# Moving the product of two tables from the middle of a step to the end of the step before it

## The chip, the cores and the metric

The kernel runs on one core of a Trainium2 chip. The metric is the time of one execution on the device, in microseconds (us). The engines are TensorE (PE, with its weight loads as PEld), VectorE (DVE), ScalarE (ACT), GpSimd (POOL) and SyncE (SP), which issues the transfers. Each runs its own list of instructions in order; they wait for each other by semaphores.

## The reference

The input x has 64 batches of 64 channels, each a row of 1024 numbers. Every channel is convolved with a kernel that is made from the parameters of a state space model, and masked by a length; the rows then pass through 64 low-rank experts with a gate over the 16 best, and the result is added to x. Cut to what matters:

```python
# conditioning: a long convolution with a generated kernel, per channel h
A = -exp(log_A_real) + 1j * A_imag            # (64 channels, 64 modes)
dtA = A * exp(log_dt)[:, None]
K = 2 * einsum('hn,hnl->hl', Cc * (exp(dtA) - 1) / A, exp(dtA[:, :, None] * arange(1024))).real
y = causal_convolution(u * mask, K) + u * mask * D;  y = y * mask

# experts: rows n = 4096, d = 1024, 64 experts of rank 16
scores = y @ Wr.T
gates = softmax(top_k(scores, 16))            # scattered into G, zero elsewhere
h = einsum('nd,krd->nkr', y, A_ffn)
out = x + 2.0 * einsum('nkr,kdr->nd', h * G[:, :, None], B_ffn)
```

## The kernel before, in words

A tile is 2 channels of 64 batches, so 128 rows of 1024 numbers; there are 32 tiles, and one step for each. A row is cut into 8 chunks of 128 positions. Within a chunk the convolution is a product with a Toeplitz matrix; what earlier chunks leave behind is carried in a state `z` of 128 numbers per row, moved from chunk to chunk. All large products are made in two parts: each operand is split in a high part (rounded, written by ACT) and a low part (the rest, written by DVE), and PE multiplies high by high, high by low and low by high.

Steps are staged. Step t makes the expert products of tile t, the convolution of tile t + 1, the tables of tile t + 2 out of sines and decays, and the sines and decays themselves of tile t + 3. The tables of the state model for a tile come about like this:

1. `theta` (ACT, L299 on) writes angles into `args`, four activations.
2. `arguments` (DVE, L467) takes whole turns off `args`; it uses the tile `turned` as scratch.
3. `sines` (ACT, L306) turns `args` into `turned`; `decays` (ACT, L310) writes `decay`, two activations. They use different function tables of ACT, so a table load stands ahead of each.
4. `make_powers` (DVE, L474) multiplies `turned` by `decay` into `powers`. It is one instruction of 128 x 520 elements and waits for both.
5. `out_factors` (DVE, L482) makes `out_raw` of `powers`, and `turn_in` (PE, L839) transposes `powers`.
6. The kernel row is made by `kernel_row` (PE, L846), copied by `copy_k` (ACT, L329), completed by `add_skip` (DVE, L503), and spread by a transfer of SP (`load_near`, L212) into the Toeplitz matrix `t_lo`.

The order on each engine is written out by hand, in a function `step` for each, a loop over t = 2 to 28 with some steps before and behind it written out singly (`first_step` is step 0). The order on ACT in a step ends like this, and it decides when the tables of t + 3 are there:

```python
                    copy_k(t + 2)
                if table:
                    sines(t + 3)
                    if not last_table:
                        theta(t + 4)
                    decays(t + 3)
```

`copy_k(t + 2)` waits for PE's `kernel_row(t + 2)`, which stands behind the first half of the last product (`down_low(0)`); only the second half and `feed(t + 2)`, the first product of the next states, come behind it on PE. `last_table` is the step t = 28.

DVE's step: it makes the states of tile t + 1 (`first_states`, `states`), with `gate(t)` in between, which reads the scores and finds the best 16 experts; then `gates_of` and `gate_part` for three parts of the expert products (`hg`), which PE waits for in `turn_hg` (L946): four transposes after the second part, four after the third. Then it makes low parts, `make_powers` and `out_factors`, more low parts, and at the end of the step the two additions `add_rows(t, 0)` and `add_rows(t, 1)` (L740), each of which waits for a half of PE's last product. `add_rows(t, 1)` releases the output stores of SP, and behind these the loads of x for the next step. `first_states(t + 1)` of the next step waits for `feed`.

Of the kernel before, what the change touches and what calls it, by code (L numbers as in the profile page):

```python
# [50 lines left out]
def build(nc, xt, x, length, parameters, a_t, b_t, wr_t, out):  # L51
# [4 lines left out]
    with ExitStack() as ctx:  # L56
# [377 lines left out]
        def _(dve):  # L434
# [39 lines left out]
            def make_powers(t):  # L474
                dve.wait_ge(s_sine, t + 1)
                dve.wait_ge(s_decay, HT * t + HT)
                if isinstance(t, int) and 0 < t <= EXACT:
                    dve.wait_ge(s_inhi, t)
                dve.tensor_tensor(out=powers[:, :, :, :], in0=turned[:, :, :, :],
                                  in1=decay[:, :, :].unsqueeze(2).to_broadcast([P, HT, 2, W]), op=ALU.mult).then_inc(s_powers, 1)  # L480
# [18 lines left out]
            def low_in(t):  # L499
                dve.wait_ge(s_inhi, t + 1)  # L500
                dve.tensor_tensor(out=in_lo[:, :, :], in0=in_ps, in1=in_hi[:, :, :].bitcast(F32), op=ALU.subtract).then_inc(s_inlo, 1)

            def add_skip(t):  # L503
                dve.wait_ge(s_kcopy, t + 1)
                at_zero = k_sb[0:1, :, PAD]
                dve.tensor_tensor(out=at_zero, in0=at_zero, in1=skip[:, bass.ds(HT * t, HT)], op=ALU.add).then_inc(s_kdone, 1)
# [11 lines left out]
            def first_states(t):  # L518
                if isinstance(t, int) and 0 < t <= EXACT:

                    dve.wait_ge(s_conv, HT * t)
                for i in range(HT):
                    dve.wait_ge(s_fed, HT * t + i + 1)
                    dve.tensor_copy(z[:, 0, i, :], conv_ps[i][:, 0:B]).then_inc(s_first, 1)
                dve.wait_ge(s_first, HT * t + HT)

            def states(t, chunks):


                n, moves = HT * t, FED - 1  # L530
                for c in chunks:
                    for i in range(HT):
                        if c > 1 and i == 0:
                            dve.wait_ge(s_state, moves * n + HT * (c - 1))
                        dve.scalar_tensor_tensor(out=part[:, i, :], in0=z[:, c - 1, i, :], scalar=step_own[:, bass.ds(n + i, 1)],  # L535
                                                 in1=conv_ps[i][:, c * B:(c + 1) * B], op0=ALU.mult, op1=ALU.add).then_inc(s_part, 1)
                    dve.stream_shuffle(swapped[:, :, :], z[:, c - 1, :, :], SWAP).then_inc(s_swap, 1)  # L537
                    dve.wait_ge(s_part, moves * n + HT * c)
                    for i in range(HT):
                        if i == 0:  # L540
                            dve.wait_ge(s_swap, moves * t + c)
                        dve.scalar_tensor_tensor(out=z[:, c, i, :], in0=swapped[:, i, :], scalar=step_other[:, bass.ds(n + i, 1)],  # L542
                                                 in1=part[:, i, :], op0=ALU.mult, op1=ALU.add).then_inc(s_state, 1)
# [150 lines left out]
            def gate(t):  # L694

                dve.wait_ge(s_up, 3 * t + 1)
                dve.tensor_copy(score_sb[:, :], scores).then_inc(s_router, 1)
                dve.max(out=top_a[:, :], in_=scores).then_inc(s_router, 1)
                dve.wait_ge(s_router, 6 * t + 2)
                dve.tensor_scalar(neg_max[:, :], top_a[:, 0:1], -1.0, None, ALU.mult).then_inc(s_negmax, 1)  # L700
                dve.match_replace(out=rest_a[:, :], in_to_replace=top_a[:, :], in_values=score_sb[:, :], imm_value=NEG).then_inc(s_router, 1)
                dve.wait_ge(s_router, 6 * t + 3)
                dve.sem_inc(s_passed, 1)
                dve.max(out=top_b[:, :], in_=rest_a[:, :]).then_inc(s_router, 1)
                dve.wait_ge(s_router, 6 * t + 4)
                dve.sem_inc(s_passed, 1)
                dve.match_replace(out=rest_b[:, :], in_to_replace=top_b[:, :], in_values=rest_a[:, :], imm_value=NEG).then_inc(s_rest, 1)

            def gates_of(t):
                dve.wait_ge(s_exp, 2 * t + 2)  # L710
                dve.scalar_tensor_tensor(out=gates[:, :], in0=exp_all[:, :], scalar=1.0, in1=exp_rest[:, :], op0=ALU.mult,
                                         op1=ALU.subtract, accum_out=gate_sum[:, 0:1]).then_inc(s_router, 1)
                dve.wait_ge(s_router, 6 * t + 5)

            def sum_gates():
                dve.tensor_scalar(gate_sum[:, 1:2], gate_sum[:, 0:1], 1.0 / SCALING, None, ALU.mult).then_inc(s_router, 1)

            def gate_part(t, n):
                psum, c0, _, width = H_PARTS[n]
                k0, k1 = c0 // R, (c0 + width) // R  # L720
                if n:
                    dve.wait_ge(s_up, 3 * t + n + 1)
                dve.tensor_tensor(out=hg[:, c0:c0 + width].rearrange("p (e r) -> p e r", r=R),
                                  in0=psum[:, 0:width].rearrange("p (e r) -> p e r", r=R),
                                  in1=gates[:, k0:k1].unsqueeze(2).to_broadcast([P, k1 - k0, R]), op=ALU.mult).then_inc(s_hg, 1)
# [14 lines left out]
            def add_rows(t, half):  # L740
                columns = slice(half * HALF, (half + 1) * HALF)
                dve.wait_ge(s_down, 2 * t + half + 1)
                dve.scalar_tensor_tensor(out=x_in[:, columns], in0=out_ps[:, half, :], scalar=gate_scale[:, :],  # L743
                                         in1=x_in[:, columns], op0=ALU.mult, op1=ALU.add).then_inc(s_o, 1)

            def first_step():
                gate(0)
                gates_of(0)
                gate_part(0, 0)
                gate_part(0, 1)  # L750
                sum_gates()
                first_states(1)
                add_skip(1)
                states(1, range(1, 3))
                gate_part(0, 2)
                states(1, range(3, 5))
                low_gated(0, 0)
                low_gated(0, 1)
                states(1, range(5, FED))
                arguments(2)  # L760
                make_powers(2)
                out_factors(2)
                for i in range(HT):
                    mask_y(1, i)
                low_in(2)
                low_out(2)
                low_x(2)
                scale_of(0)
                add_rows(0, 0)
                arguments(3)  # L770
                add_skip(2)
                add_rows(0, 1)

            def step(t, conv=True, prep=True, table=True, weights=()):
                if conv:
                    first_states(t + 1)
                    states(t + 1, range(1, MIDDLE))
                gate(t)
                if conv:
                    states(t + 1, range(MIDDLE, FED))  # L780
                gates_of(t)
                gate_part(t, 0)
                gate_part(t, 1)
                if conv:
                    low_near(t + 1)
                    low_z(t + 1)
                sum_gates()
                gate_part(t, 2)
                if prep:
                    make_powers(t + 2)  # L790
                    out_factors(t + 2)
                low_gated(t, 0)
                low_gated(t, 1)
                if conv:
                    for i in range(HT):
                        mask_y(t + 1, i)
                if prep:
                    low_out(t + 2)
                    low_in(t + 2)
                for i in weights[:4]:  # L800
                    low_weights(i)
                if conv:
                    for i in range(HT):
                        low_y(t + 1, i)
                if prep:
                    low_x(t + 2)
                for i in weights[4:]:
                    low_weights(i)
                if table:
                    arguments(t + 3)  # L810
                scale_of(t)
                add_rows(t, 0)
                if prep:
                    add_skip(t + 2)
                add_rows(t, 1)

            first_step()
            step(1, weights=LATE)
            with dve.Fori(LOOP, END) as t:
                step(t)  # L820
# [270 lines left out]
```

## Time and profile before

| | |
|---|---|
| time, median of 3 runs | 952.23 us (950.55 to 952.45) |
| time of the profiled execution | 952.23 us |
| its span | 950.4 us |
| PE busy | 924.9 us (97%) |
| PEld busy | 819.2 us (86%) |
| DVE busy | 701.0 us (74%) |
| ACT busy | 393.0 us (41%) |
| mean granted clock of PE | 0.996 |

The span is the time between the first and the last instruction that the profiler saw. Busy times count an engine's own instructions. PE's matmuls are pipelined, so that a row's duration is longer than its distance to the next row; the weight loads (PEld) run ahead of the matmuls and beside them, and the first of a group waits for the data. In the rows below, a row of a timeline has the start and the duration in us, the engine, the line, the operation, what it writes and reads, its shape and how many such instructions are merged; in brackets stands the idle time of the engine ahead of it and who ended it. A row of the windows has the stretch, its length, the busy time of each engine with its number of instructions, the granted clock of PE (1.00 is 2.4 GHz), the share of the DMA engines and GB/s.

### The profile page before, as it was taken

To read this page: it belongs to the slowest core of one execution; us is meant where nothing else is said; L and a number is where in the kernel's file an instruction comes from. 1 tells how busy PE (TensorE), PEld (TensorE's weight loads), DVE (VectorE), ACT (ScalarE), POOL (GpSimd) and SP (SyncE) were. 2 spreads that over 40 slices of the span, in tenths; PEclk is the share of its full clock that TensorE was granted. 3 is DMA by queue.
4 is the path that set the end of the run, shared out by engine and by line. 5 is a ranking of instruction groups with operands and counts; after the bars stand their busy time and mean duration, and the time that the engine had idled before them with its cause. 6 is when DMAs were issued, how large, how long until landed. Compare 5 with 4: busy or idle time off the path is not lost.

```text
span 950.4 us, 15672 instructions
## 1 busy us (share of the span) xinstructions
PE 924.9 (97%) x4772; PEld 819.2 (86%) x4772; DVE 701.0 (74%) x2443; ACT 393.0 (41%) x685; POOL 2.0 (0%) x12
## 2 busy tenths in 40 slices
PE   4899999999999999999999999999999999999998
PEld 2567888899998899998899998889999889999887
DVE  7678977787777788777778777778877778877642
ACT  4655344334344434344434434443534443443210
POOL 0000000000000000000000000000000000000000
PEclk9999999999999999999999999999999999999999
DMA  6713232222332222332222333222233222233211
GB/s 220 227 28 73 53 81 50 56 64 56 72 72 50 48 68 50 72 72 51 49 66 52 68 72 70 51 48 69 50 72 72 50 48 67 50 72 72 34 40 45
DMA packets 27983, 63.60 MB, mean 67 GB/s; under 512 B 5184, under 2 KB 13504, under 8 KB 27968
## 3 DMA queue, kind: packets, MB, share of 16 engines
q1 hardware_dynamic: 27696, 63.29, 30.0%
q8 instruction: 7, 0.11, 0.0%
q10 hardware_dynamic: 272, 0.13, 0.0%
q14 instruction: 8, 0.07, 0.0%
HBM read 42.43 MB, written 16.78 MB: 62 GB/s over the span
## 4 chain that ended last, share of the span: by engine, by line
PE 93%; DVE 4%; DMA 1%; ACT 1%; issue 0%; ACTq 0%; SPq 0%; DVEq 0%
PE out_ps L926 23%; PE h_ps L926 18%; PE out_ps L930 12%; PE h_ps L930 9%; PE turn_ps L926 7%; PE turn_ps L930 4%; PE turn_ps L948 3%; PE h_ps L935 2%; PE conv_ps L881 1%; PE conv_ps L880 1%; PE conv_ps L879 1%; PE conv_ps L863 1%; PE conv_ps L890 1%; PE conv_ps L891 1%; PE conv_ps L864 1%; PE conv_ps L862 1%
## 5 line engine op out<-in xcount | busy, mean ns | idle before, releaser
L926 PE MATMUL out_ps<-b_hi,g_hi 128*128 128x512 f32 x512 | 203.3, 397 | 0.2 <-ACT g_hi L401 0.2
L926 PE MATMUL out_ps<-b_lo,g_hi 128*128 128x512 f32 x512 | 201.1, 393 | 0.0
L743 DVE SCALAR_TENSOR_TENSOR x_in<-out_ps,gate_scale,x_in 128x512 f32<-128x512 f32 x64 | 48.0, 750 | 160.5 <-PE out_ps L930 160.4
L926 PE MATMUL h_ps<-a_hi,y_hi 128*128 128x384 f32 x480 | 163.3, 340 | 0.0
L926 PE MATMUL h_ps<-a_lo,y_hi 128*128 128x384 f32 x480 | 161.6, 337 | 0.0
L930 PE MATMUL out_ps<-b_hi,g_lo 128*128 128x512 f32 x512 | 127.3, 391 | 0.0
L930 PEld LDWEIGHTS out_ps<-b_hi,g_lo 128*128 128x128 f32 x512 | 96.1, 188 | 21.2
L926 PEld LDWEIGHTS out_ps<-b_hi,g_hi 128*128 128x128 f32 x512 | 96.3, 188 | 19.4 <-ACT g_hi L401 0.5
L926 PEld LDWEIGHTS out_ps<-b_lo,g_hi 128*128 128x128 f32 x512 | 96.3, 188 | 19.2
L542 DVE SCALAR_TENSOR_TENSOR z<-swapped,step_other,part 128x64 f32<-128x64 f32 x384 | 92.4, 282 | 11.4
L535 DVE SCALAR_TENSOR_TENSOR part<-z,step_own,conv_ps 128x64 f32<-128x64 f32 x384 | 90.4, 277 | 8.6
L930 PE MATMUL h_ps<-a_hi,y_lo 128*128 128x384 f32 x480 | 94.4, 338 | 0.0
L926 PEld LDWEIGHTS h_ps<-a_lo,y_hi 128*128 128x128 f32 x480 | 90.1, 188 | 0.0
L926 PEld LDWEIGHTS h_ps<-a_hi,y_hi 128*128 128x128 f32 x480 | 90.0, 187 | 0.0
L930 PEld LDWEIGHTS h_ps<-a_hi,y_lo 128*128 128x128 f32 x480 | 85.3, 188 | 0.0
L401 ACT ACTIVATE g_hi<-turn_ps 128x512 fp32r<-128x512 f32 x64 | 38.3, 601 | 113.2 <-PE turn_ps L948 113.2
L335 ACT ACTIVATE k_sb<-h_ps 1x256 f32<-1x256 f32 x31 | 11.7, 376 | 148.7 <-PE h_ps L850 144.4
L926 PE MATMUL turn_ps<-a_hi,y_hi 128*128 128x320 f32 x240 | 71.0, 309 | 1.7 <-DVE a_lo L571 1.7
L926 PE MATMUL turn_ps<-a_lo,y_hi 128*128 128x320 f32 x240 | 70.8, 309 | 0.0
L343 ACT ACTIVATE z_hi<-z 128x896 fp32r<-128x896 f32 x30 | 28.6, 954 | 87.0 <-DVE z L542 87.0
L391 ACT ACTIVATE exp_all<-score_sb,neg_max 128x64 f32<-128x64 f32 x32 | 11.2, 348 | 116.8 <-DVE neg_max L700 116.8
L537 DVE STREAM_SHUFFLE swapped<-z 128x128 f32<-128x128 f32 x192 | 57.0, 297 | 0.0
(198 smaller groups left out, 1504.9 us busy)
## 6 DMA issues: line engine op xcount, KB each, us to landing
xt_in<-in_xt SPq DMA_DIRECT2D x32, 512.0 KB, 3.3
x_in<-in_x SPq DMA_DIRECT2D x64, 256.0 KB, 3.7
out<-x_in SPq DMA_DIRECT2D x62, 256.0 KB, 4.3
b_in<-in_b_t SPq DMA_DIRECT2D x8, 512.0 KB, 8.5
a_in<-in_a_t SPq DMA_DIRECT2D x8, 512.0 KB, 7.6
t_lo<-k_sb SPq DMA_DIRECT2D x64, 64.0 KB, 5.5
out<-x_in SPq DMA_DIRECT2D x4, 128.0 KB, 2.3
a_in<-in_wr_t SPq DMA_DIRECT2D x1, 256.0 KB, 9.0
```

The lines of the kernel that those rows point to most:

```text
L335: act.activation(k_sb[:, :, PAD:PAD + P], source[0:1, :, :], ACT.Copy).then_inc(s_kcopy, 1)
L343: act.activation(z_hi[:, :, :, :], z[:, :, :, :], ACT.Copy).then_inc(s_zhi, 1)
L391: act.activation(exp_all[:, :], score_sb[:, :], ACT.Exp, bias=neg_max[:, :]).then_inc(s_exp, 1)
L401: act.activation(g_hi[:, 4 * bank:4 * bank + 4, :].rearrange("p c n -> p (c n)"), turn_ps[:, bank, :], ACT.Copy).then_inc(s_ghi, 1)
L535: dve.scalar_tensor_tensor(out=part[:, i, :], in0=z[:, c - 1, i, :], scalar=step_own[:, bass.ds(n + i, 1)], in1=conv_ps[i][:, c * B:(c + 1 ...
L537: dve.stream_shuffle(swapped[:, :, :], z[:, c - 1, :, :], SWAP).then_inc(s_swap, 1)
L542: dve.scalar_tensor_tensor(out=z[:, c, i, :], in0=swapped[:, i, :], scalar=step_other[:, bass.ds(n + i, 1)], in1=part[:, i, :], op0=ALU.mu ...
L743: dve.scalar_tensor_tensor(out=x_in[:, columns], in0=out_ps[:, half, :], scalar=gate_scale[:, :], in1=x_in[:, columns], op0=ALU.mult, op1= ...
L926: pe.matmul(o, hi[:, c, :], moving[:, c, columns], start=first and c == order[0] and moving is w_hi, stop=False)
L930: last = pe.matmul(o, lo[:, c, :], w_hi[:, c, columns], start=False, stop=c == order[-1])
L935: return pe.matmul(o, y_m[:, c, :], a_in[:, c, c0:c0 + width], start=c == 0, stop=c == NC - 1)
L948: last = pe.transpose(turn_ps[:, c // 4, (c % 4) * P:(c % 4 + 1) * P], hg[:, c * P:(c + 1) * P], ident[:, :])
```

## The change

In DVE's list the instruction `make_powers` is taken out of its place behind `gate_part(t, 2)`, where it made the powers of tile t + 2, and put one step earlier in time: between `add_skip(t + 2)` and `add_rows(t, 1)` at the end of a step, where it makes the powers of tile t + 3. Step 0 keeps `make_powers(2)` and gets `make_powers(3)` in addition. `out_factors(t + 2)` stays where it was. The instruction, its operands and its waits are the same; there are as many of them as before. The lists of the other engines are the same.

```diff
@@ first_step (DVE)
                 add_rows(0, 0)
                 arguments(3)
                 add_skip(2)
+                make_powers(3)
                 add_rows(0, 1)
 
@@ step (DVE)
                 sum_gates()
                 gate_part(t, 2)
                 if prep:
-                    make_powers(t + 2)
                     out_factors(t + 2)
                 low_gated(t, 0)
                 low_gated(t, 1)
...
                 add_rows(t, 0)
                 if prep:
                     add_skip(t + 2)
+                if table:
+                    make_powers(t + 3)
                 add_rows(t, 1)
```

## Rows read from the trace of the kernel before

**Rows 1.** Windows: the kernel behind its start-up, and one pass of the loop.
```profile
55.00:945.00 890.00, 886.33 (x4663) 796.94 (x4664) 661.82 (x2279) 363.51 (x635) 0.00 (x0) 1.00 0.28 59
304.08:332.24 28.16, 28.16 (x152) 25.60 (x151) 21.28 (x74) 11.97 (x22) 0.00 (x0) 1.00 0.29 61
```

**Rows 2.** Waits of PE's weight loads for the powers: total us, times, longest us.
```profile
PEld h_ps L843 <- DVE powers L479: 1.8, 2, 1.2
```

**Rows 3.** Timeline of DVE in one pass of the loop.
```profile
303.06 0.75 DVE L743 SCALAR_TENSOR_TENSOR x_in<-out_ps,gate_scale,x_in 128x512 f32<-128x512 f32 x1 [2.94 <-PE out_ps L930]
...
304.65 0.48 DVE L535 SCALAR_TENSOR_TENSOR part<-z,step_own,conv_ps 128x64 f32<-128x64 f32 x2
...
314.06 0.55 DVE L723 TENSOR_TENSOR hg<-h_ps,gates 128x384 f32<-128x384 f32 x1
...
315.85 0.15 DVE L716 TENSOR_SCALAR gate_sum<-gate_sum 128x1 f32<-128x1 f32 x1
316.27 0.56 DVE L723 TENSOR_TENSOR hg<-h_ps,gates 128x384 f32<-128x384 f32 x1 [0.27 <-PE h_ps L930]
316.75 0.69 DVE L479 TENSOR_TENSOR powers<-turned,decay 128x520 f32<-128x520 f32 x1
```

**Rows 4.** Timeline of ACT at the end of that step, first and last.
```profile
299.48 0.38 ACT L335 ACTIVATE k_sb<-h_ps 1x256 f32<-1x256 f32 x1 [4.96 <-PE h_ps L850]
...
304.92 0.70 ACT L314 ACTIVATE decay<-grid,rates 128x130 f32<-128x130 f32 x2
```

**Rows 5.** Timelines of ACT and DVE in step 0, where DVE waited.
```profile
66.55 0.70 ACT L314 ACTIVATE decay<-grid,rates 128x130 f32<-128x130 f32 x2
...
67.33 0.70 DVE L479 TENSOR_TENSOR powers<-turned,decay 128x520 f32<-128x520 f32 x1 [4.46 <-ACT decay L314]
```

**Rows 6.** Timelines of DVE, ACT and PEld, steps 0 and 1.
```profile
74.00 0.73 DVE L743 SCALAR_TENSOR_TENSOR x_in<-out_ps,gate_scale,x_in 128x512 f32<-128x512 f32 x1
...
75.03 0.47 DVE L535 SCALAR_TENSOR_TENSOR part<-z,step_own,conv_ps 128x64 f32<-128x64 f32 x2
...
77.81 0.70 ACT L314 ACTIVATE decay<-grid,rates 128x130 f32<-128x130 f32 x2
...
84.73 0.55 DVE L723 TENSOR_TENSOR hg<-h_ps,gates 128x384 f32<-128x384 f32 x1
...
87.80 0.14 PEld L948 LDWEIGHTS turn_ps<-ident,hg 128*128 128x128 f32 x1
```

**Rows 7.** Timelines of DVE, ACT and PEld, steps 1 and 2.
```profile
107.74 0.73 DVE L743 SCALAR_TENSOR_TENSOR x_in<-out_ps,gate_scale,x_in 128x512 f32<-128x512 f32 x1
...
110.57 0.70 ACT L314 ACTIVATE decay<-grid,rates 128x130 f32<-128x130 f32 x2
...
118.27 0.55 DVE L723 TENSOR_TENSOR hg<-h_ps,gates 128x384 f32<-128x384 f32 x1
...
118.86 0.42 PEld L948 LDWEIGHTS turn_ps<-ident,hg 128*128 128x128 f32 x4 [0.93 <-DVE hg L723]
```

**Rows 8.** Timeline of PEld in the pass of rows 3, transposes.
```profile
315.90 0.53 PEld L948 LDWEIGHTS turn_ps<-ident,hg 128*128 128x128 f32 x4
...
317.68 0.59 PEld L948 LDWEIGHTS turn_ps<-ident,hg 128*128 128x128 f32 x4
```

**Rows 9.** Timeline of SP's queue in that pass.
```profile
309.21 1.26 SPq L210 DMA_DIRECT2D x_in<-in_x  x2
```

**Rows 10.** Timelines of ACT and DVE, steps 28 and 29.
```profile
866.24 0.70 ACT L314 ACTIVATE decay<-grid,rates 128x130 f32<-128x130 f32 x2
...
866.26 0.75 DVE L743 SCALAR_TENSOR_TENSOR x_in<-out_ps,gate_scale,x_in 128x512 f32<-128x512 f32 x1 [3.01 <-PE out_ps L930]
```

**Rows 11.** Windows of the start-up, and PE's timeline inside the second.
```profile
16.00:20.00 4.00, 2.97 (x6) 1.55 (x6) 3.45 (x19) 2.88 (x5) 0.00 (x0) 0.69 0.75 294
28.00:36.00 8.00, 4.28 (x12) 3.33 (x12) 1.38 (x5) 3.48 (x5) 0.00 (x0) 0.79 0.91 301
...
31.20 1.22 PE L899 MATMUL out_ps<-xt_in,t_lo 128*128 128x256 f32 x2 [3.25 <-DMA t_lo<-k_sb]
```

## What was predicted, before the changed kernel ran

> **What bounds the kernel now.** I read the windows first, for the engines: behind the start-up, from 55 to 945 us, TensorE (PE) is busy 886 of 890 us, the vector engine (DVE) 662 and ScalarE (ACT) 364. One pass of the loop takes 28.16 us, from 304.08 to 332.24, and PE is busy for all 28.16 of it at the full clock [rows 1]. So in the loop any microsecond in which PE has to wait is a microsecond of the kernel, and no work taken off DVE or ACT can shorten it unless PE waits for that work. The waits say where it does: PE's weight loads waited for the powers 1.8 us in all, at 2 places [rows 2]. The timeline of DVE shows where it is idle: 2.94 us ahead of the second final addition of a step, waiting for PE (the row at 303.06) [rows 3]. That is where the change puts the multiplication. The question is whether that slack is usable: what must be finished before `make_powers(t + 3)` can start, and what is queued behind it.
>
> **What the multiplication waits for in its new place.** It reads the sine table and the decay table of tile t + 3. ACT makes both at the very end of its own step, behind the copy of the kernel row. That copy waits for PE and starts at 299.48, and behind it come a table load, the sine, four theta activations, a second table load and two decay activations, the last of which ends at 304.92 + 0.70 = 305.62 [rows 4]. Before, nobody waited for them: their tables were read 11 us later, at 316.75 [rows 3]. One row shows what a wait for the decays costs: they ended at 66.55 + 0.70 = 67.25 and the multiplication started at 67.33, so 0.08 us pass, and it takes 0.69 to 0.70 [rows 5]. In the new place it can start at 305.62 + 0.08 = 305.70. An independent DVE instruction starts 0.08 before the one ahead of it ends (316.27 + 0.56 against 316.75) [rows 3], so the second addition starts at 305.70 + 0.69 - 0.08 = 306.31. Before, it started at 303.06. It is 3.25 us late, though the multiplication itself is only 0.69.
>
> **Who waits behind it.** DVE works in order, so everything after that addition is late with it: the first states, three chunks of states, the gate, four more chunks, the gates, and then the two products that PE transposes. I follow the delay to PE.
> - From the addition to the first `part` instruction (L535) took 304.65 - 303.06 = 1.59 us in the loop, because one copy had to wait for PE's `feed` [rows 3]. With nothing to wait for it takes 75.03 - 74.00 = 1.03 [rows 6]. This absorbs 0.56.
> - The second product ended at 314.06 + 0.55 = 314.61 [rows 3]. PE can load its transpose 0.04 later (118.27 + 0.55 = 118.82 against 118.86) [rows 7], and it did so at 315.90, when its own queue came there [rows 8]. Slack 1.25, so the first transposes are 3.25 - 0.56 - 1.25 = 1.44 us late.
> - The third product had to wait for PE at 316.27. Without that it follows the gate sum (315.85 + 0.07), ends 0.56 later, and is seen at 316.52; PE came there at 317.68 [rows 3, 8]. Slack 1.16, so the second group of transposes is 3.25 - 0.56 - 1.16 = 1.53 us late. That includes the 1.44.
>
> From there the removal takes 0.69 us off DVE. Ahead of `low_gated` it needs the transposes that PE now delivers 1.53 late, so the 0.69 shortens a wait of DVE and no wait of PE. If a loop step were limited by the powers at PE's `turn_in` there would be a gain; the waits there are 1.8 us in the whole kernel [rows 2]. PE's chain then runs on as before, 1.53 us late, up to the next step, where the ACT chain again starts from PE's kernel row. Nothing catches up, since PE had no idle time in the pass to give. The cost repeats in each step.
>
> The output stores on SP's queue go out 3.25 us later, and with them the loads of x that follow on the same queue, issued at 309.21 [rows 9]. They are needed by the next step's additions, the second of which stands one pass behind 303.06, at 331.22, and the first some 4 us ahead of it [rows 1, 3]. That leaves over 10 us for a load that is 3.25 us late, so this costs nothing.
>
> **How many steps.** The loop's passes t = 2 to 27 have the full ACT chain, so steps 3 to 28 each start late: 26 x 1.53 = 39.8 us. Three transitions differ.
> - Step 0 to 1: the decays end at 77.81 + 0.70 = 78.51, the multiplication starts at 78.59, the addition at 79.20 in place of 74.00: 5.20 late. The products end at 84.73 + 0.55 + 5.20 = 90.48, and PE can load at 90.52 in place of 87.80: 2.72 us [rows 6].
> - Step 1 to 2: DVE splits weights in step 1 without a pause, so ACT's sine, which needs DVE's arguments, comes late and with it the decays, at 110.57 + 0.70 = 111.27. All of it moves by the 2.72 of the step before. The multiplication starts at 111.27 + 2.72 + 0.08 = 114.07 and the addition at 114.68 in place of 107.74, which is 6.94 late in all, 4.22 of it new. PE has no slack here: it already waited 0.93 us for the product. So 4.22 us are added [rows 7].
> - Step 28 to 29: no theta activations follow the last sine, so the decays end at 866.24 + 0.70 = 866.94, and the addition starts at 866.94 + 0.08 + 0.61 = 867.63 in place of 866.26, 1.37 late [rows 10]. That is under the 0.56 + 1.16 = 1.72 that a step absorbs: nothing.
>
> **The clock.** In step 2 PE's weight loads would now wait 0.93 + 4.22 = 5.15 us. In the start-up a wait of 3.25 us was followed by a fall of the granted clock, of whose two levels the lower one, 1.2 in place of 2.4 GHz, counts 0.50: from 28 to 36 the mean is 0.79, which is 0.21 / 0.50 x 8 = 3.4 us at the lower level [rows 11]. In such a stretch half the time is lost, 1.7 us, and I count it once, in step 2. For the bounds: 0 if it doesn't fall, and 1.7 if it does; I take 1.7, since 5.15 is longer than the wait that brought it down.
>
> **The sum.** 39.8 + 2.7 + 4.2 + 1.7 = 48.4 us. The profiled execution took 952.23 us (span 950.4 and 1.8 around it) and is the median of the three runs, so I forecast 952.2 + 48.4 = 1000.6 us. The bounds of the repeated term: 1.2 us a step if DVE's short waits between its gate instructions close up under the delay and 1.9 if the multiplication doesn't overlap its neighbours and the wait's 0.08 doubles. 26 of them give 31 to 49 us, hence 992 to 1010.
>
> **The rivals.**
> 1. *The clock falls in every step.* A loop step would now hold an idle stretch of about 1.5 us and four short transposes behind it. The start-up speaks for this: from 16 to 20 the mean clock is 0.69, though PE is idle for only 4.00 - 2.97 = 1.03 us of it [rows 11]. Against it, step 2 has a wait of 0.93 us in the same place and the clock from 55 to 945 is 1.00 [rows 1, 7]. Another 1.7 us in each of 26 steps is 44 us: 1045 us. It could also happen in some of the steps only, and then anything between 1001 and 1045 comes out. 10%. The Trainium skill, page "TensorE: Matmul & The Clock Gate", section "Why this matters for your kernels", warns of idle gaps between bursts of matmuls because the engine falls back to its lower clock; by that rule step 2 pays, which agrees with the fall behind the 3.25 us of idle in [rows 11], and the loop's shorter waits need not.
> 2. *The wait hides.* If the decay tables were ready when DVE reaches the multiplication (at 303 at the latest), it would run inside the 2.94 us for which DVE waits there, and the time would stay at 952 us. The 2.94 us of wait speak for it, the decays' end at 305.62 against it [rows 3, 4]. 3%.
> 3. *The removal pays.* PE's waits for the powers go (1.8 us) and the wait in the new place costs PE nothing, because its slack behind the products is larger than 1.16. This decides if the delay at the addition stays under 1.72 us; it gives 952.2 - 1.8 = 950.4 us [rows 2, 8]. 2%.
> 4. *A smaller stall.* The chain behind the addition gives back another 0.7 us or more somewhere, leaving under 0.8 a step: about 952 + 9 + 26 x 0.8 or less, up to 982 us. 5%.
>
> The forecast itself has 80%. With the bounds of the repeated term it covers 992 to 1010; taking in some of the cases of a partly lowered clock, I give 988 to 1018. A difference under 0.2%, 2 us, can't be told from no change here. Faster by more than that 2%, within it 3%, slower 95%.
>
> **What would show each step.** In the changed trace the multiplication (L479) should be preceded by a wait for ACT's decays of over 5 us in the loop (303.06 was the time when PE released the addition; DVE came there 2.94 us earlier, at 300.12, and the multiplication starts at 305.70: 5.6 us), in place of the 2.94 us wait of the second addition. PE's weight load for the transposes should show a wait for `hg` in nearly every step, of some 1.4 us, with a pass of 29.7 us in place of 28.16. Step 29 should show none. The granted clock should be below 1.00 once around step 2 and 1.00 in the loop. I am wrong if the pass stays near 28.16 us, if the clock falls again and again in the loop, or if the wait at L479 is there and the one at PE isn't.

## The result, and the profile after

The changed kernel takes 999.23 us (median of 4 runs, 998.63 to 1001.46) against 951.66 us before on the same chip: a ratio of 1.0505, 95% interval 1.0484 to 1.0525. The forecast was 1000.6 us, the range 988 to 1018. The profiled execution of the changed kernel took 997.6 us, its span is 995.8. One execution of the kernel before, in the job of e10, took 3285 us; it counts as slow, and the ratio there leaves it out.

The windows of the changed kernel come first (the columns are those of [rows 1]): one pass of the loop, the stretch around step 2 in pieces of 2 us, and the loop as a whole.

```profile
304.28:333.88 29.60, 28.41 (x150) 25.47 (x150) 20.99 (x75) 11.97 (x21) 0.00 (x0) 1.00 0.30 58
120.00:122.00 2.00, 0.00 (x0) 0.00 (x0) 1.89 (x11) 0.45 (x2) 0.00 (x0) 1.00 0.68 191
122.00:124.00 2.00, 0.00 (x0) 0.00 (x0) 1.90 (x11) 0.61 (x1) 0.00 (x0) 0.59 0.00 0
124.00:126.00 2.00, 1.52 (x6) 1.43 (x7) 2.00 (x5) 0.71 (x2) 0.00 (x0) 0.50 0.00 0
126.00:128.00 2.00, 2.00 (x7) 1.41 (x6) 1.83 (x6) 0.23 (x1) 0.00 (x0) 0.50 0.00 0
128.00:130.00 2.00, 2.00 (x10) 1.90 (x9) 0.33 (x1) 0.60 (x1) 0.00 (x0) 0.70 0.00 0
160.00:920.00 760.00, 730.31 (x3854) 654.55 (x3853) 538.04 (x1897) 307.40 (x539) 0.00 (x0) 1.00 0.29 58
```

A pass takes 29.60 us where it took 28.16 [rows 1], and PE is idle for 1.2 us of it, at a full clock. Between the start-up and the last steps, only step 2 shows the lower clock. The waits say who keeps PE (total us, times, longest us):

```profile
ACT exp_all L391 <- DVE neg_max L700: 199.3, 31, 13.2
DVE powers L479 <- ACT decay L314: 156.8, 30, 5.4
DVE x_in L743 <- PE out_ps L932: 80.0, 33, 6.1
PEld turn_ps L950 <- DVE hg L723: 55.7, 57, 5.2
PEld h_ps L845 <- DVE powers L479: 1.7, 2, 1.2
```

Two lines more stand ahead of PE's code than before, so L948 of before is L950 here and L843 is L845. The multiplication now waits for ACT 30 times, 5.4 us at the longest, and PE's weight loads wait for `hg` 57 times. The last line is the wait that the removal could have taken away: it was 1.8 us [rows 2] and is 1.7, since both of its places are in the start-up.

The timeline of one end of a step, ACT first, then DVE, then PE's weight loads:

```profile
286.33 0.38 ACT L335 ACTIVATE k_sb<-h_ps 1x256 f32<-1x256 f32 x1 [4.89 <-PE h_ps L852]
...
291.77 0.70 ACT L314 ACTIVATE decay<-grid,rates 128x130 f32<-128x130 f32 x2
...
292.50 0.70 DVE L479 TENSOR_TENSOR powers<-turned,decay 128x520 f32<-128x520 f32 x1 [5.42 <-ACT decay L314]
293.12 0.74 DVE L743 SCALAR_TENSOR_TENSOR x_in<-out_ps,gate_scale,x_in 128x512 f32<-128x512 f32 x1
...
294.28 0.47 DVE L535 SCALAR_TENSOR_TENSOR part<-z,step_own,conv_ps 128x64 f32<-128x64 f32 x2
...
303.68 0.55 DVE L723 TENSOR_TENSOR hg<-h_ps,gates 128x384 f32<-128x384 f32 x1
...
304.28 0.42 PEld L950 LDWEIGHTS turn_ps<-ident,hg 128*128 128x128 f32 x4 [1.51 <-DVE hg L723]
...
306.14 0.42 PEld L950 LDWEIGHTS turn_ps<-ident,hg 128*128 128x128 f32 x4 [0.23 <-DVE hg L723]
```

Read against [rows 3, 4, 8], with the copy of the kernel row as zero: ACT's chain is as long as before (291.77 - 286.33 = 5.44, before 304.92 - 299.48 = 5.44). The second addition stands at 6.79 where it stood at 3.58, which is 3.21 late. The first `part` is 2.78 late, and PE loads the first transposes at 17.95 where it loaded them at 16.42, 1.53 late. The 26 late steps look alike: from step 3 to step 28 the first transposes lie 29.60 to 29.62 apart.

The three transitions that differ, in the changed kernel (weight loads of the transposes in steps 1, 2 and 29):

```profile
89.34 0.42 PEld L950 LDWEIGHTS turn_ps<-ident,hg 128*128 128x128 f32 x4 [2.90 <-DVE hg L723]
...
124.47 0.71 PEld L950 LDWEIGHTS turn_ps<-ident,hg 128*128 128x128 f32 x4 [5.19 <-DVE hg L723]
...
924.48 0.53 PEld L950 LDWEIGHTS turn_ps<-ident,hg 128*128 128x128 f32 x4
```

I measure all parts as distances between the first transposes of neighbouring steps, since the start-up, which loads the weights, varies by some us between executions (in the traces of the runs here the first transposes of step 0 come at 53.4 to 58.1 us). Before / after:

| from step to step | before | after | difference |
|---|---|---|---|
| 0 to 1 | 32.36 | 35.13 | 2.77 |
| 1 to 2 | 31.06 | 35.13 | 4.07 |
| 2 to 3 | 28.09 | 31.77 | 3.68, of it 1.45 as in the loop and 2.23 from the clock |
| 3 to 28, 25 times | 28.16 | 29.61 | 36.2 |
| 28 to 29 | 28.16 | 28.09 | -0.07 |

The sum is 46.6 us. The span grew by 45.4; the rest is the start-up, in which this execution was 1.2 us ahead at step 0 (54.21 against 55.44).

### The profile page after: what moved, and what is told of

The parts are those of the page before. It is cut to its first block, busy times and chain, and to the rows that moved or that the text cites. A ratio compares the mean times of both kernels' runs of the same rounds, so it can differ in the third digit from the quotient of the medians.

```text
span 995.8 us, 15699 instructions
## 1 busy us (share of the span) xinstructions
PE 933.1 (94%) x4772; PEld 817.2 (82%) x4772; DVE 693.2 (70%) x2443; ACT 392.7 (39%) x685; POOL 2.0 (0%) x12
## 4 chain that ended last, share of the span: by engine, by line
PE 43%; DVE 28%; ACT 15%; issue 10%; DMA 1%; DVEq 1%; ACTq 1%; SPq 0%
PE out_ps L928 18%; DVE z L542 7%; PE out_ps L932 6%; DVE swapped L537 5%; DVE part L535 5%; ACT L314 4%; ACT L308 3%; PE turn_ps L950 3%; DVE x_in L743 2%; ACT decay L314 2%; DVE hg L723 2%; ACT turned L308 2%; ACT args L303 2%; PE h_ps L928 2%; ACT args L304 2%
## 5 line engine op out<-in xcount | busy, mean ns | idle before, releaser
L479 DVE TENSOR_TENSOR powers<-turned,decay 128x520 f32<-128x520 f32 x32 | 22.4, 701 | 158.4 <-ACT decay L314 156.8
L950 PE MATMUL turn_ps<-ident,hg 128*128 128x128 f32 x256 | 41.1, 285 | 39.4 <-DVE hg L723 39.4
L950 PEld LDWEIGHTS turn_ps<-ident,hg 128*128 128x128 f32 x256 | 28.0, 143 | 56.4 <-DVE hg L723 55.7
```

The lines of the kernel that those rows point to most:

```text
L950: last = pe.transpose(turn_ps[:, c // 4, (c % 4) * P:(c % 4 + 1) * P], hg[:, c * P:(c + 1) * P], ident[:, :])
```

## The experiments

The theory: the addition and all that DVE has queued behind it are late by what ACT needs for the decays, a step absorbs a fixed amount of that, and PE waits for the rest. The main rivals: the place in DVE's list costs, whatever the multiplication waits for; or the removal in the middle did pay and hides a part of the loss; the loss could also lie in the wait for ACT as such, whatever the delay. Where a time of "before" is given, it is the median on the same chip in the same job.

### e1: the thetas behind the decays

```diff
@@ ACT, in the changed kernel
                     sines(t + 3)
+                    decays(t + 3)
                     if not last_table:
                         theta(t + 4)
-                    decays(t + 3)
```

> The changed kernel, with one edit on ACT: the four theta activations stand behind the decays instead of between the sines and the decays. DVE's order is that of the changed kernel. The theory (the time is the wait of make_powers for ACT's last decay, less what a step absorbs): the trace of before has the decays 6.14 us behind the start of the kernel row's copy in the loop (305.62 - 299.48) and 4.35 in the one step without thetas, so they come 1.79 earlier. The second addition is then 3.21 - 1.79 = 1.4 us late in place of 3.2, which is under the 1.7 that a step absorbs: no wait of PE for hg in the loop, a pass of 28.16 us. The start-up keeps a part: 5.20 - 1.79 - 2.48 = 0.9 us in step 1, 2.4 more in step 2, and up to 1.7 for the clock. 955 to 957 us in all. The rival (it is the place of the multiplication in DVE's list that costs, whatever it waits for): about 999 us, as the changed kernel.

Measured: 957.29 us (before 952.15), ratio 1.0052, interval 1.0035 to 1.0068. With DVE's order untouched, 42 of 47 us are gone. The timeline of DVE, then PE's weight loads of steps 1 and 2, then a window around step 2 and one of the loop:

```profile
306.85 0.70 DVE L479 TENSOR_TENSOR powers<-turned,decay 128x520 f32<-128x520 f32 x1 [3.62 <-ACT decay L314]
307.47 0.74 DVE L743 SCALAR_TENSOR_TENSOR x_in<-out_ps,gate_scale,x_in 128x512 f32<-128x512 f32 x1
86.88 0.42 PEld L950 LDWEIGHTS turn_ps<-ident,hg 128*128 128x128 f32 x4 [1.19 <-DVE hg L723]
...
120.31 0.71 PEld L950 LDWEIGHTS turn_ps<-ident,hg 128*128 128x128 f32 x4 [3.50 <-DVE hg L723]
116.00:126.00 10.00, 6.82 (x31) 5.64 (x30) 8.40 (x30) 2.75 (x5) 0.00 (x0) 0.83 0.21 52
140.00:900.00 760.00, 760.00 (x4050) 690.97 (x4049) 567.68 (x2000) 313.01 (x554) 0.00 (x0) 1.00 0.31 60
```

DVE still waits 3.62 us for ACT ahead of the multiplication, in every step, and PE is busy for all 760 us from 140 to 900. So a wait of DVE as such costs nothing; 1.8 us less of it is the difference between 1.45 us a step and none. The second addition is still 1.4 us late here (307.47 - 302.48 = 4.99 us behind the copy of the kernel row, in place of 3.58). What is left is the start: 1.12 from step 0 to 1, 2.37 from 1 to 2, 1.55 from 2 to 3, together 5.0 us. The last one is the clock, which was at the lower level for 0.17 / 0.50 x 10 = 3.4 us.

### e2: the new place only from step 2 on

```diff
@@ DVE, in the changed kernel
-                make_powers(3)                       (first_step)
...
                 if prep:
+                    if middle:
+                        make_powers(t + 2)
                     out_factors(t + 2)
...
-                if table:
+                if table and not weights:
                     make_powers(t + 3)
...
-            step(1, weights=LATE)
-            with dve.Fori(LOOP, END) as t:
+            step(1, weights=LATE, middle=True)
+            step(2, middle=True)
+            with dve.Fori(LOOP + 1, END) as t:
```

> The changed kernel, but make_powers(3) and make_powers(4) are made in the middle of steps 1 and 2 as before; only from step 2 on does the end of a step make the powers of tile t + 3. The theory (the start-up costs its own sum, each loop step its own 1.45): the 26 loop waits stay, what goes is 2.8 us in step 1, 4.1 in step 2 and some 2.2 that the lower clock took in step 2: 999 - 9 = 990 us, pass 29.6 us, a granted clock of 1.00 from 55 to 940 us. The rival (the start sets the phase of the later steps, so that the loop's waits hang on it): the pass changes too, and the time is nearer to 952.

Measured: 989.11 us (before 952.15), ratio 1.0392, interval 1.0361 to 1.0424; the granted clock from 60 to 140 us is 1.00. The loop's steps lie 29.60 apart, as in the changed kernel. The start and the loop are separate sums: the medians give some 10 us for the start, the traces 8.5 (102.03 us from step 0 to step 3 in the changed kernel, 93.53 here), expected 9.

### e3: the removal undone by a multiplication without use

```diff
@@ DVE, in the changed kernel
                 if prep:
+                    dve.tensor_tensor(out=turned[:, :, :, :], in0=turned[:, :, :, :],
+                                      in1=decay[:, :, :].unsqueeze(2).to_broadcast([P, HT, 2, W]), op=ALU.mult)
                     out_factors(t + 2)
```

> The changed kernel with a second, unused multiplication of the same shape and operands at the place from which make_powers was taken (it writes the scratch tile turned, which is free there); so the removal is undone and the addition at the end stays. The theory (taking 0.69 us off DVE in the middle of a step shortened only DVE's own wait for the transposes, and what is won ahead of the low parts isn't needed by PE): 999 us or up to 2 us more. The rival (the removal did pay and hid a part of the loss): 0.6 to 0.7 us in each of some 29 steps come on top, 1016 to 1019 us.

Measured: 998.55 us (before 952.15), ratio 1.0482, interval 1.0449 to 1.0514; the changed kernel has 1.0505, interval 1.0484 to 1.0525. In the loop the steps lie 29.60 apart against 29.61: there the 0.69 us taken out of the middle of a step were worth nothing. The other rival, which had them at 17 to 20 us in all, is refuted.

In step 1 they were worth something. PE's first product of step 2 in the changed kernel, then in e3; behind it the weight loads of the transposes of steps 1, 2 and 3 in e3, and two windows of e3:

```profile
107.49 0.41 PE L928 MATMUL turn_ps<-a_hi,y_hi 128*128 128x320 f32 x1 [1.72 <-DVE a_lo L571]
...
110.12 0.41 PE L930 MATMUL turn_ps<-a_hi,y_hi 128*128 128x320 f32 x1 [2.34 <-DVE a_lo L571]
...
91.36 0.42 PEld L952 LDWEIGHTS turn_ps<-ident,hg 128*128 128x128 f32 x4 [2.88 <-DVE hg L723]
...
127.09 0.42 PEld L952 LDWEIGHTS turn_ps<-ident,hg 128*128 128x128 f32 x4 [3.51 <-DVE hg L723]
...
158.26 0.42 PEld L952 LDWEIGHTS turn_ps<-ident,hg 128*128 128x128 f32 x4 [1.50 <-DVE hg L723]
108.00:116.00 8.00, 5.88 (x29) 5.89 (x30) 4.37 (x9) 4.28 (x8) 0.00 (x0) 0.79 0.23 10
124.00:132.00 8.00, 4.90 (x19) 4.16 (x20) 7.10 (x25) 2.14 (x3) 0.00 (x0) 0.79 0.04 10
```

DVE splits weights in step 1 without a pause, so one multiplication more makes the low weights `a_lo` late, and PE waits 2.34 us for them in place of 1.72. From step 1 to 2 it takes 35.73 us in place of 35.13. So the removal won 0.6 us there. From step 1 to 3 it takes 66.90 us in both traces, but that is chance: from step 2 to 3, e3 takes 31.17 us in place of 31.77, because the lower clock took 1.63 us there and not 2.23. In e3's trace the clock fell twice, for 0.21 / 0.50 x 8 = 3.4 us each time. The first fall, behind the wait for `a_lo`, cost nothing: PE was only later at its wait for `hg`, which is 3.51 us in place of 5.19.

### e4: the tables made in ACT's idle time

```diff
@@ ACT, in the kernel of e2, for t in the loop and t = 28
                     high_x(t + 2)
+                if table and early:
+                    sines(t + 3)
+                    decays(t + 3)
+                if prep:
                     copy_k(t + 2)
                 if table:
-                    sines(t + 3)
                     if not last_table:
                         theta(t + 4)
-                    decays(t + 3)
```

> The kernel of e2 (new place from step 2 on), and on ACT in the loop sines(t + 3) and decays(t + 3) stand ahead of copy_k(t + 2), in the time in which ACT waited some 5 us for PE; theta stays behind the copy. The theory: the tables are there at about the time of the copy of the kernel row (arguments end 325.14, then sine 0.64, table load 1.28, decays 0.70: 327.8, against a copy that started at 327.64), so make_powers waits for nothing, runs inside the 2.9 us for which DVE waits for PE ahead of the second addition, and costs nothing: pass 28.16 us, 951 to 953 us. The copy of the kernel row may come 0.2 us later, which nobody waits for. The rival (the place costs in itself): the pass stays near 29.6 us and the time near 990 us.

Measured: 951.16 us (before 952.15), ratio 0.9996, interval 0.9981 to 1.0011. ACT, then DVE, at the end of one step:

```profile
328.03 0.64 ACT L308 ACTIVATE turned<-args 128x520 f32<-128x520 f32 x1 [1.20 <-DVE args L478]
328.69 1.28 ACT L314 ACT_TABLE_LOAD   x1
329.98 0.70 ACT L314 ACTIVATE decay<-grid,rates 128x130 f32<-128x130 f32 x2
330.59 0.36 ACT L335 ACTIVATE k_sb<-h_ps 1x256 f32<-1x256 f32 x1
331.21 0.70 DVE L485 TENSOR_TENSOR powers<-turned,decay 128x520 f32<-128x520 f32 x1
334.08 0.75 DVE L749 SCALAR_TENSOR_TENSOR x_in<-out_ps,gate_scale,x_in 128x512 f32<-128x512 f32 x1 [2.17 <-PE out_ps L940]
```

The decays end about when PE releases the copy (it starts 3.49 us ahead of the second addition, in place of 3.58), the multiplication waits for nothing, and DVE's idle time ahead of the second addition shrinks from 2.94 [rows 3] to 2.17 us: the multiplication runs inside it. The new place is free once its operands are there. It also wins nothing, as PE was never waiting.

### e5, e6, e7: one, two and three instructions of known length behind the addition

```diff
@@ DVE, in the kernel before (e7; e5 has the first of the three, e6 the first two)
             with dve.Fori(LOOP, END) as t:
                 step(t)
+                constant = b_hi[:, 0:7, 0:P].bitcast(F32)
+                for free in (g_lo[:, 0:7, :], y_m[:, 0:7, :], z_lo[:, :, :, :].rearrange("p c h b -> p c (h b)")):
+                    dve.tensor_tensor(out=free, in0=constant, in1=constant, op=ALU.subtract)
```

> The kernel before, with one useless instruction of DVE (128 x 896, subtract, about 1.0 us) behind the second addition of each of the 27 loop steps, where it waits for nothing. It delays what is queued behind the addition by a known amount, without any wait for ACT. The theory: a step absorbs up to about 1.6 us of delay there (0.43 in the wait of a copy for feed, 1.16 to 1.25 at PE's transposes), so 1.0 costs nothing: 952 us. A rival (DVE work in front of the gates costs PE its full length): 952 + 27 = 979 us.

> As e5 with two such instructions, 2.0 us. The theory: 2.0 - 1.6 = 0.2 to 0.4 us of wait in each of 27 steps, 957 to 963 us. A rival with full cost: 1006 us; with no slack limit at all: 952 us.

> As e5 with three such instructions, 3.0 us, near the 3.2 us by which the changed kernel's second addition is late. The theory (only the delay counts, not what causes it): 1.2 to 1.35 us of wait in each of 27 steps, 984 to 989 us. A rival (the wait for ACT costs more than its length, by the clock or by transfers): this kernel stays clearly under, near 960 us.

Measured, beside before with 951.62: e5 951.48 us (ratio 1.0001, interval 0.9991 to 1.0011), e6 958.57 (1.0078, 1.0063 to 1.0092), e7 986.34 (1.0367, 1.0348 to 1.0386). The timeline of DVE in e7, and a weight load of the transposes there:

```profile
311.23 0.75 DVE L743 SCALAR_TENSOR_TENSOR x_in<-out_ps,gate_scale,x_in 128x512 f32<-128x512 f32 x1 [2.94 <-PE out_ps L933]
311.90 1.08 DVE L823 TENSOR_TENSOR g_lo<-b_hi 128x896 fp32r<-128x896 f32 x1
312.90 1.08 DVE L823 TENSOR_TENSOR y_m<-b_hi 128x896 f32<-128x896 f32 x1
313.90 1.08 DVE L823 TENSOR_TENSOR z_lo<-b_hi 128x896 fp32r<-128x896 f32 x1
315.40 0.47 DVE L535 SCALAR_TENSOR_TENSOR part<-z,step_own,conv_ps 128x64 f32<-128x64 f32 x2
237.13 0.42 PEld L951 LDWEIGHTS turn_ps<-ident,hg 128*128 128x128 f32 x4 [1.32 <-DVE hg L723]
```

None of the added instructions waits for ACT, and the multiplication stands in its old place. The steps lie 28.16, 28.40 and 29.42 apart: 0, 0.24 and 1.26 us more for 1.00, 2.00 and 3.00 us of delay. Between the last two the cost grows by 1.02 per 1.00; laid back to zero cost, a step absorbs 3.00 - 1.26 = 1.74 us. The changed kernel lies on the same line: 3.21 - 1.45 = 1.76. The forecast had 1.72.

### e8: the multiplication just ahead of the gate

```diff
@@ DVE, in the kernel before
                     states(t + 1, range(1, MIDDLE))
+                if prep:
+                    make_powers(t + 2)
                 gate(t)
...
                 if prep:
-                    make_powers(t + 2)
                     out_factors(t + 2)
```

> The kernel before, with make_powers(t + 2) moved from behind gate_part(t, 2) to just ahead of gate(t), behind the first three chunks of states, some 3 us after ACT has made the decays. So it stands ahead of the gates as in the changed kernel, but waits for nothing. The theory: 0.6 to 0.7 us of delay is under the slack of 1.16 at the transposes, so nothing in the loop; in step 2, where there is no slack, 0.6 us: 951.7 to 952.5 us. The rival (any work moved ahead of the gates costs PE): 0.65 us in 29 steps, 970 us.

Measured: 952.82 us (before 951.62), ratio 1.0015, interval 1.0004 to 1.0026. The loop's steps lie 28.16 apart. From step 1 to 2 it takes 31.66 in place of 31.06 us, the 0.6 that was expected where there is no slack. It is also what the trace has of the difference; the other 0.6 us between the medians are not explained by it. So the multiplication can stand ahead of the gates for nothing in the loop, if it waits for nothing.

### e9 and e10: a better start

Between step 1 and the last steps, the profile of before has PE waiting for DVE only in step 2: for the low weights at its start, and 0.93 us for `hg` later [rows 7]. DVE in step 1 and PE at the start of step 2, before:

```profile
88.32 0.56 DVE L723 TENSOR_TENSOR hg<-h_ps,gates 128x384 f32<-128x384 f32 x1 [1.65 <-PE h_ps L935]
...
106.15 0.41 PE L926 MATMUL turn_ps<-a_hi,y_hi 128*128 128x320 f32 x1 [1.69 <-DVE a_lo L571]
```

e9 tries to use the 1.65 us for which DVE waits for PE in step 1:

```diff
@@ DVE, in the kernel before (weights is set in step 1 alone)
                 sum_gates()
+                if weights:
+                    make_powers(t + 2)
+                    out_factors(t + 2)
                 gate_part(t, 2)
-                if prep:
+                if prep and not weights:
                     make_powers(t + 2)
                     out_factors(t + 2)
```

> The kernel before; in step 1 alone make_powers(3) and out_factors(3) (0.7 + 1.0 us) stand ahead of gate_part(1, 2), in the 1.65 us for which DVE waits there for PE, with ACT's tables ready 10 us before. Step 1 is the one step in which DVE's work behind that place decides when PE goes on (PE's weight loads wait 2.05 us for the low weights at the start of step 2, and 0.93 us for hg later in it). The theory: DVE and with it PE are 1.6 us earlier from step 2 on: 950 us against 951.7. The rival: the wait ahead of gate_part is only shifted (PE's transposes come later, and low_gated waits for them), no difference: 951.7 us.

Measured: 951.50 us (before 951.07), ratio 1.0008, interval 0.9995 to 1.0021. The gain was expected and didn't come. DVE behind the moved instructions, and PE's load at the start of step 2:

```profile
88.51 0.69 DVE L730 TENSOR_TENSOR g_lo<-turn_ps,g_hi 128x512 fp32r<-128x512 f32 x1 [0.51 <-ACT g_hi L401]
...
90.36 0.69 DVE L730 TENSOR_TENSOR g_lo<-turn_ps,g_hi 128x512 fp32r<-128x512 f32 x1 [1.16 <-ACT g_hi L401]
...
105.30 0.19 PEld L929 LDWEIGHTS turn_ps<-a_hi,y_hi 128*128 128x128 f32 x1 [2.09 <-issue]
```

The 1.65 us came back as 0.51 and 1.16 us of waits for `g_hi`, which follows PE's transposes: this time the rival was right. As with the removal in the loop, DVE only waits in another place. e10 puts work there that waits for nothing:

```diff
@@ DVE, in the kernel of e9
+                for i in weights[:1]:
+                    low_weights(i)
                 low_gated(t, 0)
+                for i in weights[1:2]:
+                    low_weights(i)
                 low_gated(t, 1)
...
-                for i in weights[:4]:
+                for i in weights[2:4]:
                     low_weights(i)
```

> The kernel of e9 with two of the nine low weight parts of step 1 (0.6 and 1.0 us) moved into the time that e9 won and then lost again: DVE waited there 0.51 us ahead of low_gated(1, 0) and 1.16 us ahead of low_gated(1, 1) for ACT's g_hi. The theory: these 1.67 us are now filled, the weights are ready some 1.6 us earlier, and PE starts step 2 that much earlier: from the transposes of step 1 to those of step 3 it takes 57.6 us in place of 59.15, and the time is 950 us against 951.5. The rival (something else, such as y_lo or g_lo, now comes too late for PE and takes the gain): 59.1 us and no difference.

Measured: 950.61 us (before 951.21), ratio 0.9991, interval 0.9977 to 1.0006. PE's load at the start of step 2, and the first transposes of step 3, which before stood at 146.95 with step 1 at 87.80:

```profile
86.74 0.14 PEld L955 LDWEIGHTS turn_ps<-ident,hg 128*128 128x128 f32 x1
...
103.34 0.19 PEld L933 LDWEIGHTS turn_ps<-a_hi,y_hi 128*128 128x128 f32 x1 [0.32 <-issue]
...
144.16 0.53 PEld L955 LDWEIGHTS turn_ps<-ident,hg 128*128 128x128 f32 x4
```

From step 1 to 3 it takes 57.42 us in place of 59.15, and the wait at the start of step 2 is 0.32 in place of 2.09. The trace has the 1.7 us. The times can't tell it from no change: the interval holds both.

## Where the prediction was right and where it was not, point by point

- **The chain on ACT and the delay of the addition.** 3.25 us were forecast and 3.21 measured; the multiplication starts 0.03 us behind the last decay, not 0.08. DVE's wait for the decays is 5.42 us (forecast: 5.6). That the delay and not the wait costs is shown by e1, e4 and e7 together.
- **What a step absorbs.** 1.72 us were forecast from [rows 3, 6, 7, 8], 1.74 to 1.76 measured. The total is that near because two errors in its parts cancel. The way from the addition to the first `part` took 1.16 us without a wait, not the 1.03 of step 0, so 0.43 were absorbed there and not 0.56. The second four transposes, which decide, are 1.61 late (306.14 - 286.33 = 19.81 against 317.68 - 299.48 = 18.20), where 1.53 were forecast. But the step is longer by only 1.45: these four weight loads take 0.42 us where they took 0.59, and the prediction, which let PE run on "as before", had nothing for that 0.16.
- **The repeated term.** 26 x 1.45 = 37.7 us in place of 26 x 1.53 = 39.8. This is the largest error of the sum, 2.1 us: of 0.08 a step, half lies in the delay and half in what a step absorbs.
- **The removal.** Nothing was forecast. That holds in the loop; in step 1 it was wrong, as the removal saves PE 0.6 us there (e3).
- **The transitions.** 0 to 1: 2.77 (forecast 2.72). 28 to 29: nothing, as forecast; the row at 924.48 has no wait. 1 to 2: 4.07 (4.22), but the number is better than the way to it. The prediction moved all of DVE's work in step 1 by PE's 2.72 us. The traces have another path, DVE's own. The rows are the third product and the arguments in step 1, before (with the row at 88.32 in e9) and changed:

```profile
105.74 0.42 DVE L470 TENSOR_SCALAR turned<-args 128x520 f32<-128x520 f32 x1
...
90.60 0.55 DVE L723 TENSOR_TENSOR hg<-h_ps,gates 128x384 f32<-128x384 f32 x1
...
107.07 0.43 DVE L470 TENSOR_SCALAR turned<-args 128x520 f32<-128x520 f32 x1
```

  Measured from the first transposes of step 0 (55.44 and 54.21), DVE's third product is 3.51 late: its delay of over 5 us less the wait of 1.65 for PE, which is gone. The arguments are 2.56 late: of the 0.95 between, some 0.7 are the multiplication that isn't there any more, the rest lies mostly at `g_lo`, where two instructions take 1.28 us in place of 1.47. That 2.56 lies near 2.72 is luck: two terms that the prediction left out, DVE's own delay and the removal, nearly made up for each other.
- **The clock.** That it falls behind the wait in step 2 of 5.19 us (forecast 5.15) was right, and in this trace it falls there once; in e3's, with one multiplication more a step, it falls twice. The size was not: 2.23 us in place of 1.7. I had taken one low stretch as long as the one in [rows 11]. The windows from 122 to 130 give (0.41 + 0.50 + 0.50 + 0.30) x 2 / 0.50 = 6.8 us at the lower level, and PE works in about the last 4.7 of them (124.47 to 129.2), of which half is lost. In e1, with a wait of 3.50 us, it was 3.4 us and a loss of 1.55, in e3, with 3.51, 3.4 and 1.63, which is close to what was forecast.
- **Rival 1**, the clock falling in every step, didn't happen: from 160 to 920 us the granted clock is 1.00 with a wait of 1.51 us in each step. What the Trainium skill, page "TensorE: Matmul & The Clock Gate", section "Why this matters for your kernels", says of idle gaps agrees with both sides: the waits of 3.50 and 5.19 us were paid for, the 1.51 were not. In between these traces show more than a length: a weight load's wait of 2.90 us in step 1 (the row at 89.34) left the granted clock at 1.00, and in e3 it fell behind one of 2.70 (2.34 at the product).
- **Rivals 2 and 3** needed the decays before DVE's arrival, or a delay of under 1.72 us. Both are real mechanisms of this kernel: e4 makes the first true, and e1 the condition of the second (its loop delay is 1.4), and each brings the pass back to 28.16 us. **Rival 4**, less than 0.8 us a step, is refuted by the 1.45.
- **The stores and loads of x** were late and cost nothing, as forecast: PE is the only one that DVE waits for ahead of its additions.

The sum that was forecast, 48.4 us, stands against 46.6 in the traces (37.6 + 2.8 + 4.1 + 2.2 - 0.1, the first being 36.2 + 1.45), and 1000.6 us against 999.23.

## What to carry to other kernels

Idle time of an engine is free for work whose operands are there at its beginning. Work that has to wait in it delays all that is queued behind: look up when the last operand is ready before moving an instruction into a gap, then add up what is queued behind it until the first instruction that the bounding engine waits for. The cost of such a move is the delay less the slack on that way, and both could be read off one pass of the timeline here, each part to some 0.15 us. In a step where the engine works without a pause (step 1 here) there is no such slack, and what is taken off it counts too. If the place is to be used, the producer must be moved first, and even then it pays only where the bounding engine was waiting for that work.

## What the runs showed that was not expected

- The lower level of the clock lasted 6.8 us behind a wait of 5.19 us and 3.4 us behind waits of 3.50 and 3.51; what it costs hangs on how much of PE's work falls in the low stretch and has no slack behind it: 2.23, 1.55 and 1.63 us here, and nothing for the first 3.4 us in e3.
- Behind a stall, PE's two groups of four transposing weight loads take 0.42 us each, where they take 0.53 and 0.59 in a full stream; 0.16 us of the 1.61 by which the second group is late are gone behind it. Why was not tested.
- The time at which step 0 is reached goes with the clock in the start-up: 53.4 and 53.5 us in the traces of e1 and e2, which show no low stretch there, 58.1 and 58.0 in those of e4 and e5, which show 10.2 us at the lower level (from 30 to 42 us). This spread is larger than what e8 to e10 change.
